# Two routed-expert layers: a token list per slot from one-hot matmuls, rows gathered and scattered slot by slot, the first product turned

## The diff under test

In both expert layers the scatter of whole token tiles is gone. For each tile and choice two one-hot matrices are made, of the row within the slot and of the slot; their matmuls add up to the number of the token that each row of each slot holds, plus one, and zero for an empty row. GpSimd gathers each slot's 128 rows straight from the normalized rows in DRAM, up to 12 slots ahead, and scatters each slot's result to the tokens' own rows as soon as it is made; empty rows gather token 0 and are scattered to spare rows. The results come back by plain loads. The first product has the weights stationary (a copy of the slot's expert in `w1_now`) and gives its output with the hidden width on the partitions, so that it feeds the second product without transposes; its bias is added from a turned copy. The zero fill of `sorted_rows` is gone. The slot loops are written out instead of looped. Shortened:

```diff
     GROUPS = SLOTS // GS
     RING = 4
+    GATHERS = 16
+    AHEAD = 12
+    YS = 8
+    W1S = 3
+    NB = 8
+    TILES = CHOICES * NT
+    BATCHES = TILES // NB
...
-                if layer == 0:
...
-                    sp.wait_ge(zeroed, 1)
-                    for i in range(GROUPS):
-                        sp.dma_start(sorted_rows[all_slots(i)].rearrange("(k p) d -> p k d", p=P),
-                                     zeros[:].rearrange("p (k d) -> p k d", d=P)).then_inc(cleared, 16)
+                for k, e in enumerate(experts):
+                    sp.dma_start(b1_rows[k * FT:(k + 1) * FT], w[f"b1_{layer}"][e].rearrange("(f p) -> f p", p=P)).then_inc(biases_in, 16)
...
-                sp.wait_ge(scattered, (BEFORE + CHOICES) * NT * 16)
...
+                for n in range(NC):
+                    sp.wait_ge(normed_made, n + 1)
+                    sp.dma_start(normed_rows[n * CH:(n + 1) * CH].rearrange("(j p) d -> p j d", p=P),
+                                 normed[:, n * TPC:(n + 1) * TPC]).then_inc(normed_out, 16)
+                for r in range(YS):
+                    sp.wait_ge(scattered[r], in_ring(SLOTS - YS + r, YS))
+                for n in range(NC):
+                    for k in range(CHOICES):
+                        at = k * T + n * CH
+                        sp.dma_start(fetched[:, k, n * TPC:(n + 1) * TPC],
+                                     y_rows[at:at + CH].rearrange("(j p) d -> p j d", p=P)).then_inc(fetched_in[n], 16)
...
-                pool.wait_ge(routed, 1)
-                if layer == 0:
-                    pool.wait_ge(cleared, GROUPS * 16)
-                for j in range(NT):
-                    for k in range(CHOICES):
-                        at = k * NT + j
-                        nc.gpsimd.indirect_dma_start(sorted_rows, bass.IndirectOffsetOnAxis(place_index[:, at:at + 1], 0),
-                                                     normed[:, j], None).then_inc(scattered, 16)
-                for s in range(2):
-                    pool.wait_ge(y_stored[s], GROUPS // 2 * 16)
-                for j in range(NT):
-                    for k in range(CHOICES):
-                        at = k * NT + j
-                        nc.gpsimd.indirect_dma_start(fetched[:, k, j], None, expert_rows,
-                                                     bass.IndirectOffsetOnAxis(place_index[:, at:at + 1], 0)).then_inc(fetched_in[j // TPC], 16)
...
+                for i in range(BATCHES):
+                    pool.wait_ge(slot_is_made, i + 1)
+                    if i >= 2:
+                        pool.wait_ge(numbered, i - 1)
+                    nc.gpsimd.tensor_tensor(slot_has[:, i % 2, :, 1], slot_is[:, i % 2],
+                                            tile_no[:, i * NB:(i + 1) * NB, None].broadcast_to([P, NB, SLOTS]), ALU.mult).then_inc(by_tile, 1)
+                def gather(m):
+                    if m >= GATHERS:
+                        pool.wait_ge(rows_turned, (m - GATHERS) // GS + 1)
+                    nc.gpsimd.indirect_dma_start(rows_in[:, m % GATHERS], None, normed_rows,
+                                                 bass.IndirectOffsetOnAxis(token[:, m:m + 1], 0)).then_inc(gathered[m % GATHERS], 16)
+                def scatter(m):
+                    pool.wait_ge(y_made, m + 1)
+                    nc.gpsimd.indirect_dma_start(y_rows, bass.IndirectOffsetOnAxis(target[:, m:m + 1], 0),
+                                                 y_out[:, m % YS], None).then_inc(scattered[m % YS], 16)
+                pool.wait_ge(normed_out, NC * 16)
+                pool.wait_ge(token_made, 1)
+                for m in range(AHEAD):
+                    gather(m)
+                pool.wait_ge(target_made, 1)
+                for m in range(SLOTS):
+                    if m + AHEAD < SLOTS:
+                        gather(m + AHEAD)
+                    scatter(m)
...
+                for i in range(BATCHES):
+                    pe.wait_ge(row_is_made, i + 1)
+                    pe.wait_ge(by_row, i + 1)
+                    pe.wait_ge(by_tile, i + 1)
+                    for t in range(NB):
+                        last = nc.tensor.matmul(number_ps, row_is[:, i % 2, t], slot_has[:, i % 2, t],
+                                                start=(i == 0 and t == 0), stop=(i == BATCHES - 1 and t == NB - 1))
+                    last.then_inc(numbered, 1)
...
+                def turn(g):
+                    for m in range(g * GS, (g + 1) * GS):
+                        pe.wait_ge(gathered[m % GATHERS], in_ring(m, GATHERS))
+                    if g >= 2:
+                        pe.wait_ge(rows_t_made, g - 1)
                     for k in range(GS):
-                        last = nc.tensor.transpose(t_ps[:, s, k * P:(k + 1) * P], rows_in[:, s, k], ident[:])
+                        last = nc.tensor.transpose(t_ps[:, g % 2, k * P:(k + 1) * P], rows_in[:, (g * GS + k) % GATHERS], ident[:])
                     last.then_inc(rows_turned, 1)
...
+                    if n >= 2:
+                        pe.wait_ge(biased, n - 1)
+                    for f in range(FT):
+                        last = nc.tensor.matmul(h_ps[:, n % 2, f * P:(f + 1) * P], w1_now[:, n % W1S, f * P:(f + 1) * P],
+                                                rows_t[:, g % 2, k * P:(k + 1) * P], start=True, stop=True)
+                    last.then_inc(upped, 1)
+                def down(n):
+                    e = bass.ds(pe.value_load(slot_index[0:1, n:n + 1], min_val=0, max_val=E - 1), 1)
+                    if n >= 2:
+                        pe.wait_ge(y_made, n - 1)
                     pe.wait_ge(acted, n + 1)
-                    pe.wait_ge(acts_t_made, held(n - 1))
...
-                        last = nc.tensor.transpose(acts_ps[:, k % 2, f * P:(f + 1) * P], acts[:, k % RING, f * P:(f + 1) * P], ident[:])
...
+                        last = nc.tensor.matmul(y_ps[:, n % 2, 0:P], acts[:, n % RING, f * P:(f + 1) * P],
                                                 w2[:, e, f].rearrange("p a b -> p (a b)"), start=(f == 0), stop=(f == FT - 1))
                     last.then_inc(downed, 1)
...
-                    act.dma_start(b1[:, k], w[f"b1_{layer}"][e].partition_broadcast(P)).then_inc(biases_in, 16)
-                    act.dma_start(b2[:, k], w[f"b2_{layer}"][e].partition_broadcast(P)).then_inc(biases_in, 16)
+                    act.dma_start(b2[:, k], w[f"b2_{layer}"][e].partition_broadcast(P)).then_inc(b2_in, 16)
+                act.wait_ge(b1_turned, 1)
+                nc.scalar.copy(b1_t[:].rearrange("p e f -> p (e f)"), b1_ps).then_inc(b1_made, 1)
...
+                for i in range(BATCHES):
+                    act.wait_ge(slot_is_made, i + 1)
+                    if i >= 2:
+                        act.wait_ge(numbered, i - 1)
+                    nc.scalar.activation(slot_has[:, i % 2, :, 0], slot_is[:, i % 2], ACT.Identity, scale=one_up[:]).then_inc(by_row, 1)
...
-                looped(act, 0, GROUPS // 2, two_groups)
+                        activate(n, ACT.Gelu)
+                    else:
+                        with act.If(even > n):
+                            activate(n, ACT.Gelu)
+                        with act.Else():
+                            activate(n, ACT.Silu)
...
-                nc.vector.tensor_copy(place_index[:], place_of[:].rearrange("p k j -> p (k j)")).then_inc(routed, 1)
+                step(nc.vector.tensor_copy(place_index[:], place_of[:].rearrange("p k j -> p (k j)")))
+                nc.vector.tensor_scalar(slot_bits[:], place_index[:], 7, None, ALU.logical_shift_right)
+                step(nc.vector.tensor_scalar(row_bits[:], place_index[:], P - 1, None, ALU.bitwise_and))
+                nc.vector.tensor_copy(slot_no[:], slot_bits[:])
+                step(nc.vector.tensor_copy(row_no[:], row_bits[:]))
+                for i in range(BATCHES):
+                    some = slice(i * NB, (i + 1) * NB)
+                    if i >= 2:
+                        dve.wait_ge(by_row, i - 1)
+                        dve.wait_ge(by_tile, i - 1)
+                    nc.vector.tensor_tensor(slot_is[:, i % 2], count[:, None, 0:SLOTS].broadcast_to([P, NB, SLOTS]),
+                                            slot_no[:, some, None].broadcast_to([P, NB, SLOTS]), ALU.is_equal).then_inc(slot_is_made, 1)
+                    if i >= 2:
+                        dve.wait_ge(numbered, i - 1)
+                    nc.vector.tensor_tensor(row_is[:, i % 2], count[:, None, :].broadcast_to([P, NB, P]),
+                                            row_no[:, some, None].broadcast_to([P, NB, P]), ALU.is_equal).then_inc(row_is_made, 1)
+                dve.wait_ge(numbered, BATCHES)
...
+                step(nc.vector.tensor_copy(second[:], number_ps[:, 1]))
+                step(nc.vector.scalar_tensor_tensor(out=number_1[:], in0=second[:], scalar=float(P), in1=number_ps[:, 0], op0=ALU.mult, op1=ALU.add))
...
```

(179 more changed lines are left out.)

109 lines of the change are left out of this document (37 added, 72 removed).

## The computation

```python
x = x + jnp.tanh(g_xattn[0]) * _L0_xattn_ref(_layernorm(x, axis=-1), ctx_1024, ...)
x = x + jnp.tanh(g_ffn[0]) * _L0_ffn_ref(_layernorm(x, axis=-1), ...)
x = x + jnp.tanh(g_xattn[1]) * _L1_xattn_ref(_layernorm(x, axis=-1), ctx_1024, ...)
x = x + jnp.tanh(g_ffn[1]) * _L1_ffn_ref(_layernorm(x, axis=-1), ...)

def _L0_ffn_ref(x, W1, b1, W2, b2, Wg, bg):      # top 2 of 8 experts
    logits = jnp.einsum('bsd,de->bse', x, Wg) + bg
    topk_scores, topk_idx = jax.lax.top_k(logits, TOP_K)
    topk_scores = jax.nn.softmax(topk_scores, axis=-1)
    comb = (jax.nn.one_hot(idx_flat, E, dtype=x.dtype) * sc_flat[..., None]).sum(axis=1)
    h = jnp.einsum('td,edf->etf', tokens, W1) + b1[:, None, :]
    even = (jnp.arange(E) % 2 == 0)[:, None, None]
    a = jnp.where(even, jax.nn.gelu(h, approximate=False), jax.nn.silu(h))
    y = jnp.einsum('etf,efd->etd', a, W2) + b2[:, None, :]
    out = jnp.einsum('te,etd->td', comb, y)

def _L1_ffn_ref(hidden_states, w_red, wg, w1, b1, w2, b2):      # the best of 8
    red = x @ w_red
    wg_n = wg / jnp.maximum(jnp.linalg.norm(wg, axis=1, keepdims=True), 0.0001)
    gates = jax.nn.softmax(red @ wg_n.T, axis=1)
    idx = jnp.argmax(gates, axis=1)
    scores = jnp.take_along_axis(gates, idx[:, None], axis=1)
    h = jax.nn.gelu(jnp.einsum('td,edf->etf', x, w1) + b1[:, None, :], approximate=False)
    y = jnp.einsum('etf,efd->etd', h, w2) + b2[:, None, :]
    out = jnp.take_along_axis(y, idx[None, :, None], axis=0)[0] * scores
```

## The kernel as it stood

| what | value |
| --- | --- |
| time, median of 3 runs | 3100.21 us (3096.66 to 3108.66) |
| the profiled execution's own time | 3097.75 us |
| its span | 3096.0 us |
| PE busy | 2537.2 us (82%) |
| PE weight loads busy | 1646.7 us (53%) |
| DVE busy | 2232.4 us (72%) |
| ACT busy | 2017.5 us (65%) |
| POOL busy | 1525.1 us (49%) |
| mean granted TensorE clock | 0.905 |

### One profiled run, no edit

The page is one execution under the profiler, slowest core; times in us unless marked ns, Lnnn a source line. Parts: engine busy times, 40 slices in busy tenths (PEclk is TensorE's granted clock), DMA queues, the critical chain, the costliest instruction groups (busy, mean ns, idle before and its releaser), DMA issues. The chain is left out here.

```text
span 3096.0 us, 78540 instructions
## 1 busy us (share of the span) xinstructions
PE 2537.2 (82%) x29797; PEld 1646.7 (53%) x29798; DVE 2232.4 (72%) x4645; ACT 2017.5 (65%) x2811; POOL 1525.1 (49%) x935
## 2 busy tenths in 40 slices
PE   6972799999999999999999996069724999995193
PEld 4640477777777777777777775047511333332072
DVE  4754788898989898989889884246564777762263
ACT  3542798889898998988889883047511666673020
POOL 3540777777777777777777771520161000000303
PEclk9986899999999999999999997579955999997596
DMA  5985433432334323343233405111144233313212
GB/s 191 312 277 124 97 84 77 92 79 70 87 79 92 78 69 83 83 92 78 66 86 84 92 14 157 60 51 51 44 137 92 57 64 64 65 34 86 71 48 65
DMA packets 305322, 281.05 MB, mean 91 GB/s; under 512 B 74776, under 2 KB 281144, under 8 KB 304952
## 3 DMA queue, kind: packets, MB, share of 16 engines
q1 hardware_dynamic: 291472, 246.94, 32.7%
q10 hardware_dynamic: 7360, 16.81, 1.6%
q0 software_dynamic: 6144, 12.60, 1.4%
HBM read 193.31 MB, written 82.34 MB: 89 GB/s over the span
## 5 line engine op out<-in xcount | busy, mean ns | idle before, releaser
L1099 POOL TENSOR_TENSOR attention_prob<-attention_prob,attention_side 128x1024 f32<-128x1024 f32 x512 | 1119.4, 2187 | 365.2 <-ACT attention_prob L1192 365.0
L1230 DVE CUSTOM_DVE_ANT_0 attention_prob<-attention_s_ps,attention_away 128x1602 f32<-128x1602 f32 x512 | 935.5, 1827 | 171.4 <-PE attention_s_ps L1142 122.0
L1192 ACT ACTIVATE attention_prob<-attention_prob,attention_lowest 128x1602 f32<-128x1602 f32 x512 | 837.8, 1636 | 129.0 <-DVE attention_lowest L1230 124.8
L1152 PE MATMUL attention_t_ps<-ident,attention_prob 128*128 128x128 f32 (+1 forms) x6656 | 864.7, 278 | 19.6 <-POOL attention_prob L1099 6.9
L1152 PEld LDWEIGHTS attention_t_ps<-ident,attention_prob 128*128 128x128 f32 (+1 forms) x6656 | 716.7, 141 | 216.5 <-issue 177.2
L1203 ACT COPY attention_turned_sb<-attention_t_ps 128x512 f32<-128x512 f32 x1024 | 542.8, 580 | 64.8 <-PE attention_t_ps L1152 64.8
L1166 PE MATMUL attention_o_ps<-attention_turned_sb,attention_values 128*8 128x128 f32 x13312 | 459.1, 273 | 0.0
L1245 DVE TENSOR_TENSOR attention_turned_sb<-attention_t_ps,attention_side_t 128x512 f32<-128x512 f32 (+1 forms) x640 | 427.1, 684 | 18.8 <-PE attention_t_ps L1152 18.8
L1166 PEld LDWEIGHTS attention_o_ps<-attention_turned_sb,attention_values 128*8 128x8 f32 x13312 | 311.7, 89 | 76.9 <-ACT attention_turned_sb L1203 53.7
L837 DVE CUSTOM_DVE_ANT_0 attention1late_waste<-attention1late_a_ps,attention1late_away 128x449 bf16<-128x449 f32 x512 | 298.4, 625 | 58.1 <-PE attention1late_a_ps L709 54.8
L800 ACT ACTIVATE attention1late_prob<-attention1late_b_ps 128x1024 f32<-128x1024 f32 (+1 forms) x256 | 262.2, 1024 | 116.2 <-PE attention1late_b_ps L740 109.4
(11 more groups left out here) (214 smaller groups left out, 2708.1 us busy)
## 6 DMA issues: line engine op xcount, KB each, us to landing
attention_mask<-in_mask SPq DMA_DIRECT2D x32, 800.5 KB, 6.1
k_stack<-context_part SPq DMA_DIRECT2D x48, 400.2 KB, 6.1
attention_side<-in_side SPq DMA_DIRECT2D x32, 512.0 KB, 4.0
v_rows<-context_v_stage SPq DMA_DIRECT2D x16, 832.0 KB, 5.9
attention_values<-v_rows SPq DMA_DIRECT2D x64, 208.0 KB, 2.6
attention_queries<-q_stack SPq DMA_DIRECT2D x64, 192.0 KB, 4.4
context_ctx_t<-in_ctx_t ACTq DMA_DIRECT2D x14, 800.5 KB, 7.6
attention_keys<-k_stack SPq DMA_DIRECT2D x64, 150.2 KB
```

The costliest lines, as they stand in the source:

```text
L1099: nc.gpsimd.tensor_tensor(prob[:, n % NSLOT, 0:GT * P], prob[:, n % NSLOT, 0:GT * P], side[:, qt], ALU.mult).then_inc(weighted, 1)
L1152: last = nc.tensor.transpose(t_ps[0:m, bank, j * P:(j + 1) * P], prob[:, (step * HG + j) % NSLOT, kt * P:kt * P + m], ident[:])
L1192: nc.scalar.activation(prob[:, n % NSLOT], prob[:, n % NSLOT], ACT.Exp, bias=lowest[:, u:u + 1], scale=-1.0, accum_out=total[:, u:u + 1]). ...
L1230: nc.vector.tensor_tensor_reduce(prob[:, n % NSLOT].rearrange("p (a k) -> p a k", a=2), s_ps[:, :, 0:HALF], away[:, qt].rearrange("p (a k) ...
```

## Measured

Run time went down by 4.6%.

The changed kernel took 2959.86 us (median of 4, 2955.65 to 2961.47) beside 3100.31 us for the kernel before: 140 us less, a ratio of 0.9536, 95% interval 0.952 to 0.9551.

A forecast was written before the change was run, and what follows sets the result against it. The prediction took GpSimd's gather and scatter, 2.53 us a slot, to bound the slot stages of both expert layers. Savings of 88, 8 and 76 us summed to 172 us; it expected 2930 us, range 2890 to 2990.

The forecast's parts named there:

- the sum: Both expert layers: 88 and 8 us saved in the first, 76 us in the second, 172 us together.
- the slot stages: Slots of both expert layers: 144 and 80 indirect DMAs at 1.27 us, 183 and 102 us.
- the token lists: One-hot matrices on VectorE ahead of each expert layer's first gather: about 16 and 8 us.
- the chunks behind the first layer: Chunks after the first layer's first one: VectorE's pace, about 9 instead of 10 us each, 8 us saved.
- The main cause: Both expert layers: GpSimd's indirect DMAs, alone in two of three stages, overlap the slots; 88 and 76 us saved, lists counted.
- The turned product: Slots' products: activation transposes dropped, 0.6 us each, so a slot costs TensorE some 1.9 to 2.1 us.
- The step that failed first: Slots of both expert layers: GpSimd's gather and scatter, 2.53 us a slot, set the pace.
- The strongest way to no gain: Slots: TensorE at the lower granted clock, 4.3 instead of 2.55 us, 112 slots give back 196 us, 3124 us; slower 0.05.

## Review

### Why the prediction was right

It said 2930 us, 2890 to 2990, faster with 0.93; 2959.86 us was measured, 0.9536 of the kernel before (0.952 to 0.9551). The direction and the main mechanism held, GpSimd's DMAs beside the slots. One step did not: GpSimd does not set the pace of the slots. The gain was 140 us where the sum gave 172; the slot stages took 20 us and the token lists 15 us more than forecast, and the chunks behind the first layer gave 4 more than forecast.

- **The main cause** was named rightly: GpSimd's indirect DMAs stood alone ahead of the slots and behind them, in both layers, and now run beside the slots. With all gathers of a layer put ahead of its first slot, and the scatters left beside the slots, the kernel took 3092.97 us, 133 us more, and TensorE waited 153.9 us for gathered rows instead of 19.5. In the changed kernel itself the two stretches from the first indirect DMA to the first request for results are shorter by 86.3 and 42.2 us, and those behind by 20.3 and 29.4; that the results come back by plain loads was not undone alone.
- **The turned product** is the small part. With the products of before put back alone the kernel took 2987.29 us, 27 us more. In its trace, 30.0 us longer, 19 lie in the slots (2.62 and 2.61 us each instead of 2.45 and 2.41) and 10 in the attention between the layers, which it doesn't touch. Dropping a fifth of TensorE's matmul time (the activation transposes, 43.7 of some 214 us) bought less than a tenth of the slot, as VectorE's part of the loop then held TensorE up: it waited 17.1 us in the first layer for the copy of an expert's first weights.
- **The step that failed first: who sets the pace of the slots, and with it the length of their stage.** The prediction said that a gather and a scatter on GpSimd, 2.53 us a slot, set the pace, with TensorE below it at 1.9 to 2.1 us, and took 144 and 80 DMAs at 1.27 us, 183 and 102 us. From the first gather to the last scatter's start it was 191.9 and 113.3 us, 20 us more together. GpSimd was near its forecast, 2.60 us a slot where both DMAs are due, and full. But it held nobody up: TensorE waited 0.7 us for gathered rows between 2030 and 2170 us, and VectorE never for a scatter. The loop of VectorE and TensorE set the length: 17.1 and 18.9 us from the first gather to the first result, then 71 and 39 results at 2.45 and 2.41 us, then 0.6 us to the last scatter. With GpSimd's gathers out of the way the results came no faster (2.44 and 2.41 us). With VectorE's three register loads of a slot left out, the first twelve of a layer came at 1.94 us instead of 2.46; then the rows gathered ahead were used up, TensorE waited 24.8 us for rows, GpSimd's 2.61 us a slot set the pace, and the kernel took 2946.48 us, only 13 less. So the loads, which the prediction left out of the slot, are in the loop, and GpSimd is the limit next to it.
- **The second: the token lists.** Put at 16 and 8 us ahead of the first gather, they took 26.9 and 12.1, 15 us more. (The eight and four batches at the rate that the prediction names give 17 and 7.) Each batch was counted as VectorE's two one-hots alone. In fact the slot one-hot took 1.70 us instead of 0.75 in seven of the first layer's eight batches, 6.7 us, because GpSimd's product on the batch before was still running; with that product moved to VectorE it took 0.75 us in each batch. Not counted either were, in the first layer, 0.9 us of casts ahead of the batches, 2.3 us behind VectorE's last one-hot until GpSimd's and TensorE's last work was done, 1.6 us of small operations up to the token numbers, and 0.9 us until the first gather started.
- **The chunks behind the first layer** gave 12 us (first sum of results to the next attention, 94.8 to 82.4) where 8 were forecast.
- **The strongest way to no gain**, TensorE at the lower granted clock of its two levels and 4.3 us a slot, did not come: TensorE was busy 42.9 of 50 us with gaps in every slot, and the granted clock in the slots stayed at 1.00, the upper level of 2.4 GHz.
- The phases ahead of the first expert layer, which the change doesn't touch, took 6.9 us longer in the profiled execution of the changed kernel; in those of the four variants this start lay between 1896.0 and 1900.5 us. What moves it was not tried.

The hold-up of the one-hots agrees with the Trainium skill, "SBUF — State Buffer", section "Who interferes with whom": a VectorE instruction with two SBUF inputs contends with a GpSimd instruction that reads SBUF, and the one issued later waits for the whole of the other. In the trace a one-hot that started at 1961.65 us, while GpSimd's product ran until 1962.74, ended at 1963.35, 0.61 us behind it.

### What to carry to other kernels

Look in the chain of waits for an engine whose small DMAs stand in rows between two stages; if data of the next stage can be named piece by piece, those DMAs can run beside it, and that is worth more than the arithmetic saved. Then count a slot for every engine, with its register loads and its gaps between DMAs (GpSimd showed 77% busy and was full). An engine with the longest time for one piece need not set the pace: with buffers ahead and behind, and less to do at the end, GpSimd at 2.60 us a slot fell 6.5 us behind a loop of 2.50 and caught up. Look at who waits for whom; here it was TensorE for VectorE. An operation given to GpSimd beside VectorE is not free: here it held VectorE up for 0.95 us a batch, where VectorE itself does it in 0.75.

### What the runs showed of the hardware that was not expected

- GpSimd's product of 128x576 bf16 (2.06 us) cost VectorE 0.95 us a batch; VectorE does the same product in 0.75 us.
- Three register loads of an index in each slot (0.30 us each on VectorE's queue) slowed VectorE's results from 1.94 to 2.46 us over the first twelve slots of the first layer.
- VectorE's copy of 128x512 float32 from SBUF to SBUF in each slot (0.43 us) hardly touched the indirect DMAs beside it: gather and scatter have medians of 0.976 and 0.984 us with the copy, and 0.976 and 0.983 in the variant with the products of before, which has no such copy. The longest scatter is 1.228 us with it and 1.000 without. The Trainium skill, "SBUF — State Buffer", section "SBUF: two separate sides", describes GpSimd's descriptor writing as locked out during such a copy; here the runs show at most 0.23 us on single DMAs.
- An untouched stage between the two expert layers (attention 1 and the routing behind it) took between 546.4 and 556.4 us in the traces of the six kernels, which is as much as some of the differences asked about here.
